# Attention on column and row tiles of TensorE, and the keys summed by TensorE instead of GpSimd

**Profiler page.** How to read it: one execution, slowest core, us unless ns; L and a number is a source line. 1 busy time by engine, 2 the same in 40 slices (tenths; PEclk the granted TensorE clock), 3 DMA queues, 4 the chain that set the end, 5 groups by cost and what they waited for, 6 DMA issues and landing times. The chain is left out here.

```text
span 3579.5 us, 53907 instructions
## 1 busy us (share of the span) xinstructions
PE 2976.3 (83%) x17884; PEld 1609.3 (45%) x17884; DVE 2320.9 (65%) x2661; ACT 2205.3 (62%) x2489; POOL 731.4 (20%) x468
## 2 busy tenths in 40 slices
PE   3788876979988877798998887778998988868799
PEld 2344335435544433444554443443555444344355
DVE  5677656667458656667565964766756686575672
ACT  2787545447669755446777864543767777454474
POOL 0025102610004500350000540134000153024300
PEclk9999998989999999898999999989999999988899
DMA  2001564600200158350020024744002005455201
GB/s 69 18 1 34 130 162 146 170 18 0 68 31 0 41 128 227 108 146 9 0 93 6 0 76 128 209 126 110 9 9 88 0 0 135 124 175 153 63 0 53
DMA packets 137261, 274.24 MB, mean 77 GB/s; under 512 B 17219, under 2 KB 93702, under 8 KB 137094
## 3 DMA queue, kind: packets, MB, share of 16 engines
q1 hardware_dynamic: 137094, 272.01, 27.3%
HBM read 194.07 MB, written 77.88 MB: 76 GB/s over the span
## 5 line engine op out<-in xcount | busy, mean ns | idle before, releaser
L271 DVE SCALAR_TENSOR_TENSOR region<-region,cols 128x768 f32<-128x768 f32 x288 | 292.9, 1017 | 23.4 <-DVE region L271 9.8
L1011 PE MATMUL psum<-region,m_fc 128*128 (+1 forms) x768 | 290.7, 502 | 19.6 <-DVE region L1631 11.7
L692 POOL TENSOR_TENSOR work<-work,region 128x768 f32<-128x768 f32 x96 | 174.4, 1816 | 505.6 <-DVE work L1435 505.6
L1272 PE MATMUL psum<-work,m_fc 128*128 128x384 f32 x768 | 270.6, 486 | 0.0
L964 ACT ACTIVATE work<-psum,cols 128x768 f32<-128x768 f32 x192 | 173.0, 901 | 138.6 <-PE psum L1011 138.1
L1011 PE MATMUL psum<-work,m_avg 128*128 128x384 f32 x576 | 226.9, 519 | 15.1 <-ACT work L841 7.2
L1011 PE MATMUL psum<-region,m_cen 128*128 (+1 forms) x384 | 157.0, 534 | 88.0 <-DVE region L1495 49.8
L673 POOL MEMSET region<- 128x98 f32 (+1 forms) x20 | 4.1, 205 | 1034.5 <-DVE region L1625 623.8
L1505 DVE SCALAR_TENSOR_TENSOR work<-region,cols,work 128x768 f32<-128x768 f32 x192 | 200.6, 1045 | 11.5 <-DVE work L1505 5.3
L1011 PEld LDWEIGHTS psum<-region,m_fc 128*128 128x128 f32 x768 | 139.2, 193 | 146.7 <-ACT work L964 46.6
L1272 PEld LDWEIGHTS psum<-work,m_fc 128*128 128x128 f32 x768 | 145.9, 190 | 101.8
(11 more groups left out here) (232 smaller groups left out, 7106.2 us busy)
## 6 DMA issues: line engine op xcount, KB each, us to landing
work<-scratch_cpe SPq DMA_DIRECT2D x192, 196.0 KB, 4.0
work<-scratch_dwc SPq DMA_DIRECT2D x192, 196.0 KB, 4.1
work<-scratch_lepe SPq DMA_DIRECT2D x192, 196.0 KB, 3.9
region<-in_tab_ch SPq DMA_DIRECT2D x48, 768.0 KB, 5.4
region<-in_x SPq DMA_DIRECT2D x48, 384.0 KB, 3.3
region<-in_tab_tok SPq DMA_DIRECT2D x48, 384.0 KB, 3.2
out<-work SPq DMA_DIRECT2D x48, 384.0 KB, 2.3
scratch_cpe<-region SPq DMA_DIRECT2D x44, 392.0 KB, 4.2
```

Of the source, the lines that this page charges most:

```text
L271: eng.scalar_tensor_tensor(out=tgt, in0=prow(k, b, *TAPS[n]), scalar=tap_weight(conv, TAPS[n]), in1=tgt, op0=ALU.mult, op1=ALU.add).then_i ...
L692: g.tensor_tensor(tile(2 + p), tile(p), flat(2, sweep_block(sweep, b)), ALU.mult).then_inc(c["du"], 1)
L1011: last = pe.matmul(psum[:, bank + s, 0:HC], weights[:, :], moving(s), start=(n == 0), stop=(n == len(terms) - 1))
L1272: last = pe.matmul(psum[:, 4 + s, 0:HC], fc2[:, P * j:P * (j + 1)], static(tile(4 + j))(s), start=(j == 0), stop=(j == 3))
```

**Timings so far.**

| what | value |
|---|---|
| median of three runs | 3587.54 us (3580.3 to 3587.99) |
| the profiled execution: time, span | 3581.69 us, 3579.5 us |
| busy share of the span: PE, DVE, ACT, POOL | 83%, 65%, 62%, 20% |
| key stage of one image, 547 to 602 us: busy PE, DVE, ACT, POOL | 34.08, 52.03, 36.10, 21.67 of 55 us |
| attention, steady, 642 to 722 us: busy PE, DVE, ACT, POOL | 79.45, 53.17, 37.40, 50.74 of 80 us |
| attention, its filling, 612 to 642 us: busy PE, DVE | 23.00, 9.83 of 30 us |
| granted TensorE clock in these three stretches | 0.91, 1.00, 0.77 of full speed |
| DMA share in these three stretches | 0.44, 0.65, 0.25 |

**Task.**

```python
def _attn(x, Hh, Ww, qk_w, qk_b, lepe_w, lepe_b):   # x: (b, n, c), n = 96*96 tokens, c = 128, h = 8 heads, d = 16
    qk = x @ qk_w + qk_b
    q = jax.nn.elu(qk[..., :c]) + 1.0
    k = jax.nn.elu(qk[..., c:]) + 1.0
    v = x
    qr = _rope(q.reshape(b, Hh, Ww, c)).reshape(b, n, h, d)
    kr = _rope(k.reshape(b, Hh, Ww, c)).reshape(b, n, h, d)
    qh, kh, vh = (a.reshape(b, n, h, d) for a in (q, k, v))
    kmean = kh.mean(axis=1)
    z = 1.0 / (jnp.einsum('bnhd,bhd->bnh', qh, kmean) + 1e-06)
    kv = jnp.einsum('bnhd,bnhe->bhde', kr, vh) * (1.0 / n)
    out = jnp.einsum('bnhd,bhde->bnhe', qr, kv) * z[..., None]
    lepe = depthwise 3x3 convolution of v as an image, with bias
    return out.reshape(b, n, c) + lepe
...
t = shortcut + ta * act_res @ outproj_w + outproj_b      # ta is the attention's result
```

**Change tried.**

- The query product is made on two column tiles of 64: channels 64j to 64j+63 of token half s go to partitions 64s and up, columns j. Bias columns, kmean and the channel tables follow that layout.
- Attend is made of eight matmuls of 64 rows by 64 columns in place of four of 128 by 128.
- The sum of the keys: six matmuls per block with a 128x32 matrix of ones, on four column tiles in turn; GpSimd's running sum is gone. The keys now go to the tile of the Exp, so that ScalarE's Relu waits for the sums of two blocks before.
- The Relu and the combination of the queries are each cut in two, since the bias differs between the halves.
- The channel table comes in four transfers with runs of 1,536 bytes. TensorE's loop over the attention's blocks is unrolled.

```diff
                 def load_ch_table(b, p):
...
-                    sp.dma_start(R[3][:, 2 * p * BLK:(2 * p + 2) * BLK],
-                                 t["tab_ch"][ds(b, 1), :, :].rearrange("a p n -> (a p) n")).then_inc(f2_tab[p], 16)
+                    table = t["tab_ch"][ds(b, 1), :, :].rearrange("a (j c) (w s n) -> (a c) w s j n", j=2, w=2, s=2)
+                    for w in range(2):
+                        for s in range(2):
+                            sp.dma_start(region_tile(3, 2 * p + w)[CM * s:CM * s + CM, :].rearrange("p (j n) -> p j n", j=2),
+                                         table[:, w, s]).then_inc(f2_tab[p], 16)
...
-                def ksum(b, p):
-
-                    g.wait_ge(ready, 1)
-                    g.wait_ge(f1_k, done(i, b))
-                    if isinstance(b, int) and b == 0:
-                        g.wait_ge(e2_sum, done(i, NB - 1))
-                        g.tensor_copy(region_tile(3, 10), tile(p)).then_inc(f1_ksum, 1)
-                    else:
-                        g.wait_ge(f1_ksum, done(i, b - 1))
-                        g.tensor_tensor(region_tile(3, 10), region_tile(3, 10), tile(p), ALU.add).then_inc(f1_ksum, 1)
-
-                pipelined(g, NB, [(3, ksum)])
...
                     a.wait_ge(f1_bias, done(i, b))
-                    a.wait_ge(f1_k, done(i, b - 2))
+                    a.wait_ge(f1_kv, done(i, b - 2))
                     a.activation(tile(2 + p), tile(p), ACT.Relu, scale=-1.0).then_inc(f1_min, 1)
                     a.wait_ge(f1_min, done(i, b))
                     a.activation(tile(2 + p), tile(2 + p), ACT.Exp, scale=-1.0).then_inc(f1_exp, 1)
-                    a.wait_ge(f1_kv, done(i, b - 2))
                     a.activation(by_tile(tile(4 + p)), kin[:, :, P:2 * P], ACT.Copy).then_inc(f1_vT, 1)
...
-                    a.activation(halves(region_tile(3, 8 + p)), pair(0), ACT.Relu, scale=-1.0, bias=col("q_nb"))\
-                        .then_inc(f2_min, 1)
+                    for j in range(2):
+                        last = a.activation(region_tile(3, 8 + p)[:, HC * j:HC * (j + 1)], psum[:, j, 0:HC], ACT.Relu,
+                                            scale=-1.0, bias=col("q_nb", j))
+                    last.then_inc(f2_min, 1)
...
+                    for n in range(NT):
+                        j = n % 4
+                        first = isinstance(b, int) and b == 0 and n < 4
+                        final = isinstance(b, int) and b == NB - 1 and n + 4 >= NT
+                        last = pe.matmul(psum[32 * j:32 * j + 32, 7, 0:P], ones32[:, :],
+                                         tile(2 + p)[:, P * n:P * (n + 1)], start=first, stop=final)
                     last.then_inc(f1_kv, 1)
...
-                for n in range(NT):
-                    last = pe.matmul(psum[:, 6, 300:301], region_tile(3, 10)[:, P * n:P * (n + 1)], col("one"),
-                                     start=(n == 0), stop=(n == NT - 1))
-                last.then_inc(kv_pe, 1)
+                pe.matmul(psum[:, 6, 300:301], region_tile(3, 8)[:, 2 * P:3 * P], col("part"), start=True, stop=True)\
+                    .then_inc(kv_pe, 1)
...
                     pe.wait_ge(f2_phi, done(i, b - 1))
-                    product(0, [(w_q, image_rows(0, b))]).then_inc(f2_q, 1)
+                    for j in range(2):
+                        for s in range(2):
+                            last = pe.matmul(psum[CM * s:CM * s + CM, j, 0:HC], w_q[:, CM * j:CM * j + CM],
+                                             image_rows(0, b)(s), start=True, stop=True)
+                    last.then_inc(f2_q, 1)
...
-                    product(2, [(kmean, static(tile(p)))]).then_inc(f2_den, 1)
+                    for j in range(2):
+                        last = pe.matmul(psum[:, 2 + j, 0:HC], kmean[j][:, :], static(tile(p))(j), start=True, stop=True)
+                    last.then_inc(f2_den, 1)
...
-                    for s in range(2):
-                        pe.matmul(psum[:, 4 + s, 0:HC], kv[:, :], static(region_tile(3, 4 + p))(s), start=True, stop=False)
-                        last = pe.matmul(psum[:, 4 + s, 0:HC], kv_rot[:, :], static(region_tile(3, 6 + p))(s), start=False,
-                                         stop=False)
+                    pe.sem_inc(shift_begun, 1)
+                    for which, weights in enumerate((kv, kv_rot)):
+                        for j in range(2):
+                            for s in range(2):
+                                half = slice(CM * s, CM * s + CM)
+                                last = pe.matmul(psum[CM * j:CM * j + CM, 4 + s, 0:HC], weights[half, CM * j:CM * j + CM],
+                                                 static(region_tile(3, 4 + 2 * which + p)[half])(j), start=(which == 0),
+                                                 stop=False)
                     last.then_inc(f2_num, 1)
...
-                pipelined(pe, NB, [(3, attend), (3, convolve), (4, project), (0, query), (1, denominator)])
+                pipelined(pe, NB, [(3, attend), (3, convolve), (4, project), (0, query), (1, denominator)], unrolled=True)
...
-                    v.scalar_tensor_tensor(out=tile(p), in0=tile(p), scalar=1.0, in1=tile(2 + p), op0=ALU.add,
+                    v.scalar_tensor_tensor(out=tile(2 + p), in0=tile(p), scalar=1.0, in1=tile(2 + p), op0=ALU.add,
                                            op1=ALU.max).then_inc(f1_k, 1)
...
-                    v.scalar_tensor_tensor(out=halves(tile(p)), in0=pair(0), scalar=col("q_b1"),
-                                           in1=halves(region_tile(3, 8 + p)), op0=ALU.add, op1=ALU.max).then_inc(f2_phi, 1)
+                    for j in range(2):
+                        half = slice(HC * j, HC * (j + 1))
+                        last = v.scalar_tensor_tensor(out=tile(p)[:, half], in0=psum[:, j, 0:HC], scalar=col("q_b1", j),
+                                                      in1=region_tile(3, 8 + p)[:, half], op0=ALU.add, op1=ALU.max)
+                    last.then_inc(f2_phi, 1)
```

More of the change, by code:

```diff
@@ L44, with pipelined @@
 CHIP_COLS = ["fc1_o", "mag_s", "mag_o", "mag_ns", "mag_no", "ph_s", "ph_o", "ph_ns", "ph_no", "nalpha", "xz_b",
-             "in_o", "act_o", "q_b1", "q_nb", "w3_s", "spare", "zero", "one", "eps", "tiny", "Dsum", "root", "root2"]
+             "in_o", "act_o", "q_bs", "q_b1", "q_nb", "w3_s", "spare", "zero", "one", "part", "eps", "tiny", "Dsum", "root", "root2"]
 def tap_column(tap):
     return 3 * (tap[0] + 1) + tap[1] + 1
-def pipelined(eng, count, stages):
+def pipelined(eng, count, stages, unrolled=False):
     deepest = max(lag for lag, _ in stages)
@@ L64, in pipelined @@
     start = min(deepest + 1, count)
-    pairs = (count - 1 - start) // 2
+    pairs = 0 if unrolled else (count - 1 - start) // 2
     for t in range(start):
@@ L237, in build @@
         kbias = mat("kbias")
-        kv, kv_rot, kmean = mat("kv"), mat("kv_rot"), mat("kmean")
+        kv, kv_rot = mat("kv"), mat("kv_rot")
+        kmean = [mat(f"kmean{j}") for j in range(2)]
+        ones32 = mat("ones32", 32)
         fc1 = mat("fc1", 4 * P)
@@ L249, in sided @@
             return i * (6 * NB) + (b * 2 + (convs.index(conv) * 2 * NB + taps))
-        groups = {"fc1_b": 4, "taps": 36, "l1taps": 6, "l1_D": 4, "fc1_o": 4}
+        groups = {"fc1_b": 4, "taps": 36, "l1taps": 6, "l1_D": 4, "fc1_o": 4, "q_bs": 4, "q_b1": 2, "q_nb": 2}
         at, width = {}, 0
@@ L340, in build @@
         f1_kv = signal("f1_kv", "p")
-        f1_ksum = signal("f1_ksum", "g")
         f1_sum_begun = sem("f1_sum_begun")
@@ L446, in build @@
         ]
+        for j in range(2):
+            for s in range(2):
+                loads.append((cols[CM * s:CM * s + CM, at["q_bs"] + 2 * j:at["q_bs"] + 2 * j + 2],
+                              t["cols"][CM * j:CM * j + CM, at["q_b"]:at["q_b"] + 2]))
         for conv in shifted:
@@ L714, in middle @@
                 clear_frame(padded(1))
-                def ksum(b, p):
-                    g.wait_ge(ready, 1)
-                    g.wait_ge(f1_k, done(i, b))
-                    if isinstance(b, int) and b == 0:
-                        g.wait_ge(e2_sum, done(i, NB - 1))
-                        g.tensor_copy(region_tile(3, 10), tile(p)).then_inc(f1_ksum, 1)
-                    else:
-                        g.wait_ge(f1_ksum, done(i, b - 1))
-                        g.tensor_tensor(region_tile(3, 10), region_tile(3, 10), tile(p), ALU.add).then_inc(f1_ksum, 1)
-                pipelined(g, NB, [(3, ksum)])
                 def turned(b, p):
                     g.wait_ge(f2_phiz, done(i, b))
-                    g.wait_ge(f2_tab[p], landed(i, b, p))
+                    g.wait_ge(f2_tab[p], i * (32 * NB) + (b * 32 + (64 - 32 * p)))
                     g.wait_ge(f2_num, done(i, b - 2))
@@ L1200, in middle @@
                 pe.wait_ge(kv_vec, i * 4 + 1)
-                pe.wait_ge(f1_ksum, done(i, NB - 1))
```

(40 more changed lines are left out.)

**After the run.** Change in run time: -2.4%.

| | before | after |
|---|---|---|
| median | 3587.76 us (4 runs, 3580.3 to 3595.11) | 3499.54 us (4 runs, 3497.1 to 3514.0) |
| ratio of after to before, 95% interval | | 0.9764 (0.9743 to 0.9786) |
| span of the profiled execution | 3579.5 us | 3512.2 us |

The kernel became 88 us faster. The execution that was profiled is the slowest of the four of after.

A forecast was written before the change was run, and what follows sets the result against it. VectorE was taken to pace the key stage, slowed by GpSimd, and TensorE the attention. The terms sum as 3587.5 - 34 - 38 - 5 + 4 = 3514 us, range 3490 to 3548 us.

The forecast's parts named there:

- The key stage was set by VectorE, and GpSimd slowed it: Key stage: VectorE's four instructions fill 4.58 us per block; with GpSimd idle the rotary pair loses about 1.0 us.
- The block that the forecast took for an idle GpSimd: Key stage before the change: one block whose rotary pair took 1.85 us, against 2.92 us beside GpSimd's adding.
- Its size: Key stage: a chain through bias, Relu and Exp allows 3.8 us per block; 0.75 us on 46 blocks, about 34 us.
- The forecast cost of the new sum on TensorE: Key stage: the new ones' matmuls cost TensorE under half a microsecond per block, in time it has idle.
- Attend on four tiles at once: Attention: attend goes from eight passes in a row to sixteen, four at a time, 1.28 us less per block.
- The rival of the forecast: Attention: 64-wide tiles don't overlap, 3.8 us more on 48 blocks, kernel at about 3730 us; chance of slower 0.05.
- The cost of the changes of shape: Attention on TensorE: three more changes of tile shape at 0.1 to 0.15 us give back 0.35 us per block.
- The gain of the attention as a whole: Attention: TensorE's period goes from 8.75 to 7.8 us per block, on some 40 steady blocks 38 us.
- The costs that the forecast put on the filling and the table's smaller transfers: Pipeline filling and channel table: split instructions and smaller table transfers cost perhaps 4 us.
- The passage between the stages: Between key stage and attention: ten short matmuls go, some small VectorE operations come, 5 us less in all.
- VectorE and GpSimd still fit, but barely: Attention: 6.3 us of VectorE and 5.4 us of GpSimd work fit 7.8 us; the wait for GpSimd's products becomes tight.
- The sum: Whole kernel: 3587.5 less 34 (keys), 38 (attention) and 5 (passage), plus 4 (filling and transfers), gives 3514 us.

**Why the prediction was right, and where its terms were off.**

The measured 3499.54 us lies within the forecast range of 3490 to 3548 us, below the forecast 3514 us. Before, the kernel took 3587.76 us.

**The main causes.** Two, of nearly the same size, each timed by itself. With the sum of the keys moved from GpSimd to TensorE alone the kernel took 3541.0 us, 0.9865 of before. With the attention's tiles, its table transfers and its unrolled loop alone it took 3538.6 us, 0.9864 of before. Within the second it is attend that became shorter, from 2.68 to 1.45 us per block; loop and transfers were not run by themselves.

**The key stage was set by VectorE, and GpSimd slowed it: right, and shown.** The forecast took the pair of rotary products from 2.92 us to 1.85 us when GpSimd falls idle; it measured 1.82 us. The rival reason, the wait for GpSimd's sum that VectorE no longer has and the other tile for the keys, is excluded: with GpSimd adding two tiles in each block beside the changed kernel, for nobody, the pair went back to 2.8 us, the block from 3.70 to 4.49 us, and the kernel to 3540.0 us. The product all but stands still while the add runs; the add took 1.82 us there and began 0.70 us ahead of the pair, and the pair ended 1.67 us after the add, where it needs 1.81 us undisturbed. The block that the forecast took for an idle GpSimd, with 1.85 us, was not quite that: a copy of 0.82 us on GpSimd ended 0.17 us after that pair had begun. The Trainium skill ("SBUF — State Buffer", Who interferes with whom) says that a VectorE instruction with two SBUF inputs contends with a GpSimd instruction that reads SBUF, its second input coming through a read interface that both use, and that one with at most one SBUF input outside the 2-port modes does not. The trace agrees on both sides: the products with two SBUF inputs lost about 1.0 us per pair, and the addition of the bias, with one input in PSUM, took 0.94 us beside the add as well as without it.

**Its size: a little too small.** The forecast put 3.8 us per block, for the chain of bias, Relu, Exp and next combination; it was 3.70 us, and it is that chain that ends last now (Exp ends at 577.58 us, the combination starts at 577.62 us, VectorE had been free since 577.48 us). Forecast 34 us, as 46 blocks at 0.75 us, measured 39.6 us over the four stages. It was 40 blocks at 0.83 us, since the first period of each image, 6.48 us, stayed as it was, and four at 1.6 us: in the last block of each image GpSimd's add and the pair had begun together and the pair took 3.43 us, now 1.83 us. The forecast cost of the new sum on TensorE, under half a microsecond per block, was 0.64 us, and harmless.

**Attend on four tiles at once: right, and shown by the trace.** Attend went from 2.68 to 1.45 us, close to the forecast 1.28 us less. A pass is not shorter on a 64x64 tile (508 ns against 502 ns); four start within 0.02 us of one another and run side by side. The rival of the forecast, tiles that don't overlap, with the kernel at 3730 us, did not come.

**The cost of the changes of shape: mis-sized.** The forecast put 0.35 us per block for three more changes and a period of 7.8 us; the period is 7.97 us. The time between the starts on TensorE beyond the passes themselves adds up to 0.93 us per block after (0.17, 0.18, 0.20, 0.18 and 0.20 us at five changes) and to 0.43 us before (0.12 and 0.17 us at its two changes, 0.12 and 0.02 us at hand-overs without one). So the three more cost 0.5 us together. The Trainium skill ("TensorEngine Tiling (Array Packing)", Tiling Modes, Key Properties) says that a change of the tiling mode drains TensorE and that different tiles load weights and multiply in parallel. The trace fits both: 0.17 to 0.20 us at each change, though a hand-over without one had up to 0.12 us too, and sixteen passes in 1.45 us. With the denominator put next to the projection, which saves one change, the one block of each image in which TensorE waited for nobody took 7.78 us, 0.2 us less than 7.97 us.

**The gain of the attention as a whole: too small in the forecast, 38 us, or 34 us with the cost of its filling, against 44.5 us with the filling in it.** The forecast had 40 blocks at 0.95 us; the steady blocks were 32, eight per image, at 0.79 us, 25 us in all. What was left out are the two ends of the pipeline. There attend waits for VectorE's sum over the block before, so that the chain is attend, convolution and three instructions of VectorE, and the whole 1.2 us that attend lost counts: the two last blocks went from 8.17 and 8.23 us to 7.05 and 7.06 us (9 us over the four images), the first from 9.87 to 8.61 us in the first image (5 us over the four), and what follows the last attend in the first image from 14.1 to 12.7 us (6 us over the four). The costs that the forecast put on the filling and the table's smaller transfers, 4 us, were 0.4 us in the first image, from 17.8 to 18.2 us up to the first attend, and 1.2 us over the four. The granted clock has its part in the figures of the ends: from the first attend to the second it took 8.6 us at a granted clock of 0.81 and 7.05 us at 1.00, and the forecast had no term for it. It makes the 44.5 us uncertain by some 6 us: with the attention's changes alone the same stages took 5.9 us less.

**The passage between the stages: the wrong sign.** Forecast 5 us less, measured 1.6 us more. The fewer single-column matmuls did pay: with the sum of the keys moved alone the four passages took 3.2 us less. But the attention's layout makes four instructions on 64x64 pieces out of one, twice: 1.07 us for kmean (0.28 us before) and 0.93 us for kv (0.29 us before). With the attention's changes alone the passages took 5.7 us more. The forecast named these small operations and did not price them.

**VectorE and GpSimd still fit, but barely: right.** In the steady blocks TensorE waits for nobody; attend starts 0.8 to 1.5 us after GpSimd's product has ended. With the denominator ahead of the query, which starts the query 1.4 us later, nine of the twelve attends of an image started 0.10 us after the end of that product, with gaps of 0.6 to 0.7 us in every second block, and the kernel took 3514.2 us (3508.95 to 3535.13).

**The sum.** The changed stretches of the profiled execution gave 82.5 us, forecast 73 us. The key stage gave 5.6 us more than forecast and the attention with its filling 10.5 us more, while the passages missed by 6.6 us the other way. That the sum came so near is in part luck: misses of opposite sign, and too many blocks counted at the steady gain, which stood for gains that the forecast did not see.

**What to carry to other kernels.**

Where VectorE sets the pace with an operation on two SBUF tensors, look at what GpSimd does at the same moment: an add "for free" on GpSimd cost VectorE 1.0 us in each pair of products and 0.8 us of each 4.5 us block here, and TensorE did the same sum in 0.64 us of its idle time. Compare one undisturbed instance of an instruction in the trace with the others; here it gave the later duration within 0.03 us. When matmuls are cut into tiles, count the passes and divide by the tiles, then add 0.2 us for each change of shape, as measured here, and price every small instruction that the new layout multiplies. Look at the first and the last blocks by themselves, as another chain sets them. Before an order of matmuls is changed to save a change of shape, see which engine's work the new order makes late: here 0.2 us per block were saved and more was lost to a wait for GpSimd, which an attend 0.10 us behind the end of GpSimd's product gives away even where no gap is seen.

**What the runs showed that was not expected.**

- The order in which matmuls of different tiles stand in the program made no difference: 1.45 us with kv on all four tiles first, 1.47 us tile by tile.
- When both began together, GpSimd was held up too. In the last key block of before its add began 0.04 us after VectorE's pair and took 2.57 us in place of 1.82 us, and the pair took 3.43 us. The timelines of that block, of VectorE and of GpSimd:

```profile
598.88 3.43 DVE L1551 TENSOR_TENSOR region<-work,region 128x768 f32<-128x768 f32 x2
```

```profile
598.92 2.57 POOL L725 TENSOR_TENSOR region<-region,work 128x768 f32<-128x768 f32 x1 [2.69 <-DVE work L1542]
```

Which of the two products waited is seen when the pair is taken singly (least, middle and longest duration in ns, first and last start):

```profile
L1551 DVE TENSOR_TENSOR region<-work,region x2: 958/1756/2554, 598.9 to 599.8; 128x768 f32<-128x768 f32 x2
```

They took turns, whole instructions at a time. The first product had begun before the add and took 0.96 us, as it does alone, while the add was held up and became 0.75 us longer; the second took 2.55 us and ended 0.82 us after the add (602.31 against 601.49 us).
